# Dealing TensorE and VectorE work anew to the slots of a recurrence in a fused two-FFN block

**Profiler page.** The page is one execution under the profiler, slowest core; times in us unless marked ns, Lnnn a source line. Parts: engine busy times, 40 slices in busy tenths (PEclk is TensorE's granted clock), DMA queues, the critical chain, the costliest instruction groups (busy, mean ns, idle before and its releaser), DMA issues.

```text
span 956.0 us, 35313 instructions
## 1 busy us (share of the span) xinstructions
PE 905.3 (95%) x11742; PEld 752.2 (79%) x11742; DVE 797.5 (83%) x5026; ACT 499.0 (52%) x2898; POOL 245.3 (26%) x630
## 2 busy tenths in 40 slices
PE   5779999999999999999999999999999999999987
PEld 5567778888888888888888888888888878887776
DVE  5577778889899989899999999898989898876654
ACT  5323446465555556565656565555555554544333
POOL 4232121413132322323141413132322311111110
PEclk9899999999999999999999999999999999999999
DMA  7000000000000000000000000000000000000000
GB/s 224 29 2 4 3 5 2 5 2 3 9 2 8 3 8 3 8 3 8 3 8 3 8 3 3 7 3 8 3 8 3 5 3 5 3 5 1 4 2 7
DMA packets 12582, 10.16 MB, mean 11 GB/s; under 512 B 2064, under 2 KB 11632, under 8 KB 12400
## 3 DMA queue, kind: packets, MB, share of 16 engines
q1 hardware_dynamic: 12400, 7.89, 2.9%
HBM read 6.84 MB, written 1.05 MB: 8 GB/s over the span
## 4 chain that ended last, share of the span: by engine, by line
PE 79%; DVE 9%; issue 5%; ACT 4%; DMA 1%; SPq 1%; POOL 0%; DVEq 0%
PE gu L1056 33%; PE zb L1102 23%; PE dn L1080 21%; DVE hist L929 5%; ACT feed L713 3%; DVE hidden L881 1%; DVE feed L960 1%; PE zb L983 1%; PE zb L986 1%; PE zb L1004 1%; DMA w<-expert_up 1%; DMA out<-acc_b 1%; ACT silu L719 0%; DVE acc_a L899 0%; DVE acc_b L899 0%
## 5 line engine op out<-in xcount | busy, mean ns | idle before, releaser
L713 ACT ACTIVATE feed<-zb 128x4 f32<-128x4 f32 x2048 | 286.7, 178 | 410.4 <-PE zb L1102 405.4
L1056 PE MATMUL gu<-xs,w_hi 128*128 128x256 f16 (+3 forms) x2160 | 423.3, 269 | 13.0 <-DVE hidden L881 7.1
L929 DVE TENSOR_TENSOR_SCAN hist<-coef,feed 128x24 f16<-128x24 f32 x2048 | 322.6, 195 | 79.0 <-ACT feed L713 47.1
L1102 PEld LDWEIGHTS zb<-hist,wh_hi 128*128 128x128 f16 x4096 | 257.8, 96 | 144.3 <-DVE hist L929 101.6
L1102 PE MATMUL zb<-hist,wh_hi 128*128 128x2 f16 x4096 | 341.3, 170 | 22.8 <-DVE hist L929 14.3
L1080 PE MATMUL dn<-wd,hidden 128*128 128x128 f32 (+1 forms) x1974 | 358.4, 283 | 0.3
L1056 PE MATMUL gu<-xs,w_lo 128*128 128x256 f16 (+3 forms) x1080 | 287.4, 269 | 0.0
L1080 PEld LDWEIGHTS dn<-wd,hidden 128*128 128x128 f32 (+1 forms) x1974 | 280.0, 191 | 5.6 <-DVE hidden L881 0.7
L1102 PE MATMUL zb<-hist,wh_lo 128*128 128x2 f16 x2048 | 272.2, 164 | 0.0
L881 DVE SCALAR_TENSOR_TENSOR hidden<-gu,silu 128x128 f32<-128x128 f32 (+1 forms) x864 | 236.6, 274 | 18.9 <-ACT silu L719 17.4
L960 DVE TENSOR_TENSOR feed<-hist 128x16 f32<-128x16 f16 (+1 forms) x1099 | 200.4, 182 | 39.9 <-DVE hist L929 0.9
(11 more groups left out here) (128 smaller groups left out, 563.2 us busy)
## 6 DMA issues: line engine op xcount, KB each, us to landing
w<-expert_gate SPq DMA_DIRECT2D x3, 352.0 KB, 6.5
w<-expert_up SPq DMA_DIRECT2D x3, 352.0 KB, 6.9
x<-x SPq DMA_DIRECT2D x32, 32.0 KB, 2.1
wd<-expert_down SPq DMA_DIRECT2D x4, 256.0 KB, 6.8
out<-acc_b SPq DMA_DIRECT2D x32, 32.0 KB, 1.8
wd<-expert_down SPq DMA_DIRECT2D x2, 192.0 KB, 7.5
w<-expert_gate SPq DMA_DIRECT2D x2, 176.0 KB, 7.0
w<-expert_up SPq DMA_DIRECT2D x2, 176.0 KB, 6.4
```

The source lines that it names most:

```text
L713: act.activation(c_slots, z.unsqueeze(2).to_broadcast([P, SEQS, 2]), ACT.Tanh, scale=1.0 / Z_SCALE).then_inc(c_ready[l], 1)
L929: dve.tensor_tensor_scan(out=hist[:, place(g, l):place(g, l) + STATE], data0=at_step(coef[l][d % 2], t), data1=feed[g % 2][:, l].rearrange ...
L1056: mm = pe.matmul(dst, part[g][:, r], src[:, low, c], start=(g == 0 and p == 0), stop=(p == last), skip_group_check=True)
L1102: mm = pe.matmul(z, wh16[w][:, l, :], hist[:, place(g - 1, l) + slot:place(g - 1, l) + STATE:SLOTS], start=False, stop=(n == 2), skip_grou ...
```

**Timings so far.**

- median of 3 runs: 957.86 us (956.97 to 958.43)
- profiled execution: 957.81 us, span 956.0 us
- PE busy: 905.3 us, 95%
- PE weight loads: 752.2 us, 79%
- DVE (VectorE) busy: 797.5 us, 83%
- ACT (ScalarE) busy: 499.0 us, 52%
- POOL (GpSimd) busy: 245.3 us, 26%
- chain that ended last: PE 79%, DVE 9%, issue 5%, ACT 4%

**Task.**

```python
x = L0_attn_x                      # 2 sequences x 1024 steps x 128, f32
x = x + 0.5 * ffn(layernorm(x))    # shared expert + top 2 of 8 experts, hidden size 352
x = x + rnn2(layernorm(x))
x = x + 0.5 * ffn(layernorm(x))    # the same weights as the first

def _ffn(x, gw, uw, dw):
    return jax.nn.silu(x @ gw.T) * (x @ uw.T) @ dw.T

# rnn2: two layers, each: x_n = norm(x) * g + b; u, v = split(x_n @ W_in.T + b_in); then 1024 steps of
gate = jax.nn.sigmoid(u_t)
cand = jnp.tanh(v_t + h @ W_h.T + b_h)
h_new = gate * cand + (1.0 - gate) * h
y = h_new @ W_out.T + b_out        # and the layer gives x + y
```

**Modification.** The dealing of the FFN work and the places of the small stages are computed and chosen anew; no instruction is added or taken away. `deal` no longer counts ten equal units a job but takes each down product as one unit of size two. It lets at most five passes into a slot (those of the small stages, now worked out from the AT_ tables, among them), lets a gate or up pass go ahead of a down product that doesn't fit, and holds a job's passes back until three slots after the last pass of the job two before it. `plan` keeps a sum of VectorE's work on either side of the feed addition of each slot, and puts a weighted addition where the overrun grows least, on either side, within seven slots. All the positions in the AT_ tables are new.

```diff
--- before.py
+++ after.py
@@ -51,9 +51,19 @@
 
 
 
-ROOM = 5.2
-TAKEN = {8: 2, 10: 2.5, 11: 2, 15: 1.6, 21: 2, 23: 2.5, 24: 2, 27: 1.6, 36: 2, 39: 1.2, 43: 2, 46: 1.2}
-DVE_BUSY = (13, 15, 25, 27, 39, 51)
+
+MOST, ROOM = 5, 4.9
+VECTOR_FREE, VECTOR_FRONT, VECTOR_ROOM = 169, 245, 412
+
+PASSES = dict(turned=1.2, project_v=2, project_u=2, project_b=0.6, read_out=1.6, logits=0.5)
+VECTOR_NS = dict(stats_x=210, moments_x=110, normed=250, y=220, stats_y=210, moments_y=110, x=220, stats=210,
+                 moments=110, low=210, top_logit=90, total=90, inv_total=90, top_probs=90, top_index=180,
+                 inv_pair=80, inverse=160)
+MULTIPLY_NS, GATHER_NS = 200, 275
+
+REACH = 7
+
+BANK_FREE = 3
 EPS = 1e-5
 GUARD = 1e-20
 X_SCALE = 16.0
@@ -83,25 +93,22 @@
 
 
 
-AT_IN1 = dict(stats_x=1, moments_x=2, normed=10, gate0=26, gate1=27,
-              inverse0=28, inverse1=36, inverse2=44, inverse3=45, inverse4=58, inverse5=62,
-              inverse6=66, inverse7=69,
-              rstd_y=3, rstd_x=6, biased=22, saved=40,
-              turned=17, project_v=21, project_u=23, project_b=23, y=20, affine=18, gate_tanh=24)
-AT_IN2 = dict(read_out=31, y=31, stats_y=32, moments_y=34, normed=40, gate0=51, inverse0=52, gate1=61,
-              inverse1=65, inverse2=74, inverse3=75, inverse4=80, inverse5=86, inverse6=90, inverse7=104,
-              biased=33, rstd_y=35,
-              turned=43, project_v=47, project_u=49, project_b=49, affine=44, gate_tanh=50)
-AT_JOIN = dict(read_out=55, x=55)
+AT_IN1 = dict(stats_x=2, moments_x=3, rstd_y=4, rstd_x=6, normed=7, turned=9, affine=11, project_v=15, y=15,
+              project_b=16, project_u=16, gate_tanh=17, biased=18, gate0=20, gate1=27, inverse0=27,
+              inverse1=38, saved=40, inverse2=49, inverse3=53, inverse4=54, inverse5=62, inverse6=72,
+              inverse7=76)
+AT_IN2 = dict(read_out=31, y=31, stats_y=32, biased=33, moments_y=35, rstd_y=36, normed=41, turned=43,
+              affine=45, project_v=47, project_b=48, project_u=48, gate_tanh=49, gate0=50, inverse0=51,
+              inverse1=68, gate1=70, inverse2=71, inverse3=79, inverse4=86, inverse5=95, inverse6=103,
+              inverse7=125)
+AT_JOIN = dict(read_out=55, x=57)
 AT_FFN = dict(
-    a=dict(stats=72, moments=76, normed=84, low=103, top_logit=99, total=108, inv_total=111,
-           top_probs=115, top_index=116, inv_pair=122,
-           rstd=77, exps=100, probs=112, pair=116, mix=123,
-           turned=87, logits=93, high=88, full=89, logits_copied=96),
-    b=dict(stats=56, moments=57, normed=70, low=79, top_logit=83, total=93, inv_total=94,
-           top_probs=98, top_index=100, inv_pair=107,
-           rstd=58, exps=84, probs=95, pair=99, mix=108,
-           turned=73, logits=79, high=74, full=75, logits_copied=82))
+    a=dict(stats=41, moments=45, rstd=46, normed=52, turned=82, high=84, full=89, low=93, logits=94,
+           logits_copied=98, top_logit=100, exps=101, total=108, inv_total=113, probs=114, top_probs=117,
+           pair=118, top_index=118, inv_pair=122, mix=123),
+    b=dict(stats=58, moments=61, rstd=62, normed=67, turned=69, high=71, full=74, logits=77, logits_copied=80,
+           top_logit=81, exps=82, total=89, inv_total=90, probs=91, low=96, top_probs=99, pair=100,
+           top_index=111, inv_pair=121, mix=122))
 
 IN1 = dict(
     dve=["stats_x", "moments_x", "normed", *(f"inverse{n}" for n in range(PIECES))],
@@ -314,46 +321,96 @@
 
             return SECOND_SPAN if n == 0 else SPAN
 
+        tables = (IN1, AT_IN1), (IN2, AT_IN2), (JOIN, AT_JOIN), (FFN_IN, AT_FFN["a"]), (FFN_IN, AT_FFN["b"])
+        taken = [0.0] * STEPS
+        vector = [[0, 0] for _ in range(STEPS)]
+        for stage_steps, at in tables:
+            for step, passes in PASSES.items():
+                if step in at:
+                    taken[at[step] // 2 % STEPS] += passes
+            for step in stage_steps["dve"] + (["low"] if "low" in at else []):
+                vector[at[step] // 2 % STEPS][at[step] % 2] += VECTOR_NS[step.rstrip("01234567")]
+
         def deal(n):
 
             first, end = span_of(n)
-            room = [ROOM - TAKEN.get(slot % STEPS, 0) for slot in range(first, end + STEPS)]
+            room = [ROOM - taken[slot % STEPS] for slot in range(first, end + STEPS)]
             if n == 0:
                 room[:START - first] = [much + SECOND_ROOM for much in room[:START - first]]
             share = 10 * JOBS / sum(room[:end - first])
-            slots, slot, left = [], 0, room[0] * share
-            while len(slots) < 10 * (JOBS + BEHIND):
-                while left < 0.5:
+            todo = [(j, u) for j in range(JOBS + BEHIND) for u in range(10) if u not in (1, 3)]
+            dealt, slot, left, used = {}, 0, room[0] * share, taken[first % STEPS]
+            last = {}
+
+            def free(unit):
+
+
+                return unit[1] < 4 or unit[0] < 2 or slot >= last.get(unit[0] - 2, slot) + BANK_FREE
+
+            while todo:
+                down = todo[0][1] in (0, 2)
+                size = 2 if down else 1
+                ahead_of = next((unit for unit in todo if unit[1] > 3), None)
+                if free(todo[0]) and left >= size - 0.5 and (used + size <= MOST or left > 4):
+                    unit = todo.pop(0)
+                elif left >= 0.5 and down and used + 1 <= MOST and ahead_of and free(ahead_of):
+                    unit = ahead_of
+                    todo.remove(unit)
+                    size = 1
+                else:
                     slot += 1
                     left += room[slot] * share
-                slots.append(n * STEPS + first + slot)
-                left -= 1
-            return slots
+                    used = taken[(first + slot) % STEPS]
+                    continue
+                if unit[1] > 3:
+                    last[unit[0]] = slot
+                dealt[unit] = n * STEPS + first + slot
+                left -= size
+                used += size
+            return dealt
 
         def plan():
 
             products, silus, multiplies = {}, {}, {h: {} for h in "ab"}
             downs, gathers = {h: {} for h in "ab"}, {h: {} for h in "ab"}
             units = {n: deal(n) for n in range(-1, TILES + 3)}
-            busy = {units[n][10 * j + 9] + 1 for n in units for j in range(JOBS)}
+            busy = {}
+
+            def over(slot, half=0, more=0):
+
+                work = busy.get(slot, vector[slot % STEPS])
+                front, rest = work[0] + (0 if half else more), work[1] + (more if half else 0)
+                return max(0, max(VECTOR_FREE, front) + rest - VECTOR_ROOM, front - VECTOR_FRONT)
+
+            def put(places, ns):
+
+                slot, half = min(places, key=lambda place: over(*place, ns) - over(place[0]))
+                busy.setdefault(slot, list(vector[slot % STEPS]))[half] += ns
+                return 2 * slot + half
+
             for n, slots in units.items():
                 for j in range(JOBS):
                     for p in range(6):
-                        products.setdefault(slots[10 * j + 4 + p], {}).setdefault((n, j), []).append(p)
-                    made = slots[10 * j + 9] + 1
+                        products.setdefault(slots[j, 4 + p], {}).setdefault((n, j), []).append(p)
+                    made = max(slots[j, 4 + p] for p in range(6)) + 1
                     silus.setdefault(2 * made, []).append((n, j))
-                    down = dict(a=slots[10 * (j + BEHIND)], b=slots[10 * (j + BEHIND) + 2])
                     for m, h in enumerate("ab"):
-                        multiplies[h].setdefault(2 * made + 1 + m, []).append((n, j))
-                        downs[h].setdefault(2 * down[h] + 1, []).append((n, j))
-                    if j % CHUNKS == CHUNKS - 1:
-                        slot = down["b"]
-                        for h in "ab":
-                            slot += 1
-                            while 3 <= n <= TILES + 1 and (slot in busy or slot % STEPS in DVE_BUSY):
-                                slot += 1
-                            busy.add(slot)
-                            gathers[h].setdefault(2 * slot + 1, []).append((n, j))
+                        multiplies[h].setdefault(put([(made + m, 1 - m)], MULTIPLY_NS), []).append((n, j))
+                        downs[h].setdefault(2 * slots[j + BEHIND, 2 * m] + 1, []).append((n, j))
+            for n, slots in units.items():
+                for j in range(CHUNKS - 1, JOBS, CHUNKS):
+                    slot = slots[j + BEHIND, 2]
+                    for h in "ab":
+                        slot += 1
+                        end = slot + 1
+                        if 3 <= n <= TILES + 1:
+
+                            after, i = divmod(n * JOBS + j + 1 + CHUNKS, JOBS)
+                            end = min(slot + REACH, (n + 1) * STEPS if j == JOBS - 1 else slot + REACH,
```

(4 more changed lines are left out.)

**Estimate beforehand.** The prediction took TensorE to bound the kernel, with the recurrence's loop close behind. Of about 16 us PE idle time in the steady part it expected about 7 us back, giving 951 us, with a range of 941 to 961 us.

**Effect.** The kernel now needs 1.3% more time.

The changed kernel takes 971.47 us (median of 4, 967.77 to 971.83) against 958.14 us for the kernel before beside it: ratio 1.0127, interval 1.0096 to 1.0159. It is slower. The profiled execution took 971.23 us, its span is 969.4 us.

What follows compares the result with a forecast made beforehand.

Steps and rivals of the forecast that it cites:

- the way to the other side: Product groups fall behind their silu and multiply: 0.4 us in each of 16 tiles, 6 us, 964 us; slower's chance 0.23.
- the waits' list: PE waits in 400 us: recurrent matmuls wait for a scan 18 times, 4.2 us, longest 0.4 us; steady part 8 us.
- The pot: PE idle time in the steady part, 100 to 884 us: 1.15 us average in 14 stretches, about 16 us to win.
- The mechanism that was right: Whole down products and a five-pass cap even out slots; additions placed around the feed addition take VectorE off the chain.
- The start and the end: The parts of the kernel where work is thin; claimed to hardly change.

**Why the prediction was wrong.**

I forecast 951 us, 7 us faster, in a range of 941 to 961 us; the kernel came out at 971.47 us, 13 us slower.

**The main cause.** The new dealing starts many more jobs at the moment at which their PSUM bank comes free. A job is one chunk of an expert; its six gate and up passes write a bank of PSUM (the matmuls' output memory) that VectorE's last multiply of the job two before must have read. The new rule on banks allows a start three slots after that earlier job's last pass. But that multiply is placed behind the scan of slot + 2, and it is this same scan that releases TensorE's recurrent group of slot + 3. Multiply and group run side by side, the group issues in 0.16 us, the multiply takes 0.27 us, and a gate pass that is next in TensorE's fixed order starts 0.21 us behind the last recurrent matmul, not 0.03 us. That it is this multiply the semaphore times say: of 198 such late passes in 13 tiles of the changed kernel, 180 start 0.13 to 0.14 us after its update. Counted from the plan, 20 of a tile's 27 jobs start there instead of 12, and 12 instead of 3 in a slot that has five passes, where nothing can absorb 0.18 us. What late gate passes add to slots grew from 0.66 to 2.65 us a tile. With only TensorE's order turned round in those slots, the down products ahead of the gate passes, the changed kernel took 954.1 us instead of 971.5 us. The kernel before, which had a quarter of that wait, won only about 5 us by the same edit (953.6 us). No run moved the start of the jobs itself one slot later.

**The second cause.** A weighted addition could be put as far as the slot before the down product that needs its bank, and behind the feed addition there. One stood so in each tile: its slot took 1.23 us. Ending the range one slot earlier gave 964.1 us.

**The step that failed: TensorE's own wait for a bank.** The forecast took 7 us back out of PE's idle time and set nothing against it. Later bank reuse stood only in the way to the other side, as product groups that fall behind their silu and multiply, priced at the longest wait seen, 0.4 us once a tile, 6 us in all. The wait fell on the gate passes at the head of TensorE's fixed order, in 18 slots of a tile against 5 or 6 before, and the added delay came to 2.0 us a tile. I had also read the waits' list (4.2 us for scans in 400 us) as the full list of TensorE's waits. A wait of 0.2 us on a weight load doesn't appear there, but on the page as idle time of the weight loads ahead of the gate and up passes: 30.6 us before, 43.5 us after, 19.0 us with the down products put first.

**The pot was wrong too.** I took PE's idle time, 16 us in the steady part, as all that a better order could win. PE busy stood at 54.3 to 55.4 us in 56 us before and after, while the number of matmuls in a stretch fell by 0.4 to 3%. Measured by the slot, the floor is the recurrence's loop, 732 ns, against a mean of 799 ns before: 67 ns in each of 960 slots, 65 us, not 16 us. The same holds downwards: 2.65 us a tile of late gate passes and 0.93 us of late down products hardly show as idle time of PE. On the busy share the Trainium skill (Perfetto Trace Analysis, Identifying the Most-Contended Engine) says that that of matmuls is no good measure of how near TensorE is to its limit, because matmuls are pipelined; the weight loads' busy share is one of the two that it names instead. This case's traces agree in part: from 148 to 878 us PE's busy time went from 714.2 to 711.8 us and that of the weight loads from 598.1 to 594.8 us, both by less than the 0.9% of matmuls that went missing there (9,640 to 9,551), the second nearer to it.

**The mechanism that was right.** I said that counting a down product whole and capping the slot would even out the filler, and that the additions' new places would take VectorE off the chain. Both happened: slots full without a gap fell from 1.44 to 0.51 us a tile, late scans from 1.78 to 0.74 us. That is about 2.0 us a tile won. It was outweighed by 2.0 us more of late gate passes and 0.7 us more of late down products, which makes 0.65 us a tile, 10 us in 15 tiles; slots 64 to 1,023 took 8.5 us more. With the down products first in both kernels, these slots take 757.4 us with the new dealing and 761.7 us with the old. So what I counted on is worth about 4 us there, once the wait is out of the way; over the whole program the two are level (954.1 and 953.6 us), since the new start and end cost as much.

**The start and the end** I took as unchanged. They account for the rest: 2.9 us won ahead of slot 0, 4.1 us lost in the first 64 slots, 3.6 us behind the last slot. With the old tables back the kernel took 962.4 us and the first 64 slots and the end shrank by 4.1 and 3.0 us; with the old dealing back it took 962.7 us and the first 64 slots shrank by 4.5 us. So in these profiles, one of each kernel, the loss at the start needs both parts, and no run took the start alone. 3.3 us of the 4.1 us lie in slots 0 to 3, which took 6.9 us instead of 3.6 us. There the granted clock differs too (the third number from the end; first the kernel before, then the changed one):

```profile
20.00:60.00 40.00, 30.14 (x282) 24.30 (x283) 27.43 (x113) 14.52 (x59) 10.84 (x22) 0.87 0.11 29
```

```profile
20.00:60.00 40.00, 31.68 (x275) 26.15 (x273) 27.00 (x108) 15.39 (x61) 13.86 (x29) 0.80 0.13 29
```

Of the first 64 slots, 12.5 us are at the lower granted level (1.2 GHz) in the changed kernel and 3.4 us in the kernel before, and slots 0 to 3 of the changed kernel lie wholly at it, those of the kernel before not at all. With the additions ended earlier the order in these slots is the same as in the changed kernel; there 8.6 us were at the lower level, and the 64 slots took 58.1 instead of 58.8 us. So the clock has a part. How large is open: the four kernels that took 53.5 to 54.7 us had 0.9 to 3.4 us at that level, the three that took 58.1 to 58.8 us had 5.0 to 12.5 us, and no run separates the clock from the order. Behind the last slot the changed kernel has 3.4 us at the lower level from 948.3 us on, which the kernel before has not. A pair of down products on the chain took 0.52 us in it and 0.28 us behind it, and the chain is PE's work all through it, so by my estimate it makes about half of the 3.6 us. Whole executions point the same way: the changed kernel took 967.8 us in the one whose mean granted clock was 0.996 and 971.2 to 971.8 us in the three at 0.989 to 0.991. Between 100 and 884 us the granted clock is 1.00 in both kernels, so the main cause isn't touched by it.

**What to carry to other kernels.**

When the engines run in a fixed order, "the buffer is free in slot n" has to be said of the consuming engine's place inside the slot: release and use that hang on the same event race each other, and the user should come behind independent work, as was run here, or a slot later, which was not. Price a schedule by the length of each slot against the loop's floor and by the gap in front of each group, not by the busy share; and when one rule packs more slots full, look for the short waits that used to be absorbed.

**What the runs showed of the hardware.**

Down products put right behind the two-column recurrent matmuls lost some 81 ns against the same products behind a gate pass, in all 20 slots of a tile that were turned round: the f32 weight loads start 0.11 us apart where the recurrence's f16 loads start 0.03 us apart. The Trainium skill (TensorE: Matmul & The Clock Gate, Weight-path perf modes) has the fast weight load only for 128 weights of a type other than fp32. The spacing here is in line with that, but no run changed the type, so nothing here shows that this is the reason. Down products delayed by 0.98 us more a tile, some 16 us in 16 tiles, are most of what the reordering fell short of the 31 to 42 us that I expected of it; it won 17 us.

A gate pass that waits for a multiply starts 0.13 to 0.14 us after the multiply's semaphore update, in 180 of 198 cases in the changed kernel and in 132 of 147 in the kernel before.
